# Linear attention on one core: the state update as two matmuls into a state of two halves, with one bank for numerators

### What does this kernel compute?

```python
qf = jax.nn.elu(q) + 1.0
kf = jax.nn.elu(k) + 1.0
def step(carry, inp):
    state, z = carry
    q_s, k_s, v_s = inp
    state = state + k_s[..., :, None] * v_s[..., None, :]
    z = z + k_s
    num = jnp.einsum('bhe,bhed->bhd', q_s, state)
    den = jnp.einsum('bhe,bhe->bh', q_s, z)[..., None] + EPS
    return ((state, z), num / den)
```

### What does the change do?

The upper keys multiply the upper and the lower values in one matmul of 256 columns, into two neighbouring parts of the state; lower keys by upper values go to the second part. The state then takes two PSUM banks, the numerators keep one. VectorE makes the lower state in two operations (first part minus its upper copy, then plus the second part). In the lists, D1 now stands between C13 and U11, C23 between U20 and U21, D3 between U32 and U33; on ScalarE O10, O20, O21 and, in the first tile, O01 come earlier.

```diff
 ORDER_PE = """
-... U10 C13 U11 D1 J30 ...
+... U10 C13 D1 U11 J30 ...
-U20 U21 C23 D2 Z22 U22 ...
+U20 C23 U21 D2 Z22 U22 ...
-C00' T0' C01' U32 U33 D3 J11' ...
+C00' T0' C01' U32 D3 U33 J11' ...
 ORDER_ACT = """
-... L22 X23 N12 A12 O10 L23 X24 A13 O11 ...
+... L22 X23 O10 N12 A12 L23 X24 A13 O11 ...
-... S34 H1' A22 N22 H2' O20 X33 L32 H3' A23 X34 L33 N23 O21
+... S34 H1' O20 A22 N22 H2' X33 L32 H3' O21 A23 X34 L33 N23
 START_ACT = """
-w16 A03 X14 N03 L14 S20 O01 w17 w18 K1 N10
+w16 A03 X14 O01 N03 L14 S20 w17 w18 K1 N10
-START_ROUND = (job_bank("D", 0), job_bank("T", 1), job_bank("J", 2, 0), NB, NB + 1)
-START_BANK = {job: START_ROUND[i % (NB + 2)] for i, job in enumerate(START_JOBS[:12])}
+START_ROUND = (job_bank("D", 0), job_bank("T", 1), job_bank("J", 2, 0), NB)
+START_BANK = {job: START_ROUND[i % (NB + 1)] for i, job in enumerate(START_JOBS[:12])}
 LAST_PE = """
-... U10 C13 U11 D1 J30 ... U20 U21 C23 D2 ...
+... U10 C13 D1 U11 J30 ... U20 C23 U21 D2 ...
-        Vh, Vl = at(132, "Vh", [P, NCH, KV * HD], F32R), at(148, "Vl", [P, NCH, KV * HD], F32R)
+        St = at(209, "St", [P, HD])
+        V_parts = at(132, "V_parts", [P, 3, NCH, KV * HD], F32R)
+        Vh, Vl = V_parts[:, 0], V_parts[:, 2]
-        pnum = [ctx.enter_context(nc.psum_tensor(f"pnum{i}", [P, G * CH], F32)) for i in range(2)]
-        pst = ctx.enter_context(nc.psum_tensor("pst", [P, KV * HD], F32))
+        pnum = ctx.enter_context(nc.psum_tensor("pnum", [P, G * CH], F32))
+        pst = [ctx.enter_context(nc.psum_tensor(f"pst{i}", [P, KV * HD], F32)) for i in range(2)]
+        def state_part(g, i):
+            return pst[g // 2][:, (2 * (g % 2) + i) * HD:(2 * (g % 2) + i + 1) * HD]
                     elif kind == "Z":
-                        for k, (a, b) in enumerate(((Kth, Vh), (Kth, Vl), (Ktl, Vh))):
-                            last = nc.tensor.matmul(pst[:, hd], a[:, c, :], b[:, c, hd], start=False, stop=(k == 2),
-                                                    skip_group_check=True)
-                        last.then_inc(state_done, 1)
+                        both = pst[g // 2][:, 2 * (g % 2) * HD:2 * (g % 2 + 1) * HD].rearrange("p (s e) -> p s e", s=2)
+                        nc.tensor.matmul(both, Kth[:, c, :], V_parts[:, 0:3:2, c, hd], start=False, stop=False,
+                                         skip_group_check=True)
+                        nc.tensor.matmul(state_part(g, 1), Ktl[:, c, :], Vh[:, c, hd], start=False, stop=True,
+                                         skip_group_check=True).then_inc(state_done, 1)
                     elif kind == "U":
-                        num = pnum[u % 2][:, :].rearrange("p (h t) -> p h t", h=G)
+                        num = pnum[:, :].rearrange("p (h t) -> p h t", h=G)
-                        pe.wait_ge(num_free, upto(m, d, NU, u - 2))
+                        pe.wait_ge(num_free, upto(m, d, NU, u - 1))
@@ ScalarE
-                        nc.scalar.activation(Sh[u % 2][:, :], pst[:, g * HD:(g + 1) * HD], ACT.Copy).then_inc(s_hi, 1)
+                        nc.scalar.activation(Sh[u % 2][:, :], state_part(g, 0), ACT.Copy).then_inc(s_hi, 1)
@@ VectorE
                     elif kind == "N":
                         dve.wait_ge(s_hi, upto(m, d, NU, u))
-                        nc.vector.tensor_tensor(Sl[u % 2][:, :], pst[:, g * HD:(g + 1) * HD], f32(Sh[u % 2][:, :]),
-                                                ALU.subtract).then_inc(s_lo, 1)
+                        dve.wait_ge(unit_done, upto(m, d, NU, u - 2))
+                        dve.wait_ge(state_done, upto(m, d, NU, u - 1))
+                        nc.vector.tensor_tensor(St[:, :], state_part(g, 0), f32(Sh[u % 2][:, :]),
+                                                ALU.subtract).then_inc(s_cut, 1)
+                        dve.wait_ge(s_cut, upto(m, d, NU, u))
+                        nc.vector.tensor_tensor(Sl[u % 2][:, :], state_part(g, 1), St[:, :],
+                                                ALU.add).then_inc(s_lo, 1)
```

More of the change, by code:

```diff
@@ L44 @@
 ORDER_PE = """
-J21 U03 C11 C12 Z10 J22 J23 J24 Z11 U10 C13 U11 D1 J30 Z12 J31 C20 U12 Z13 C21 T2 U13 J32 J33 Z20 J34 Z21 C22
-U20 U21 C23 D2 Z22 U22 J00' Z23 T3 U23 C30 J01' Z30 C31 C32 J02' J03' U30 J04' Z31 U31 V0' Z32 J10' Z33 C33 V1'
-C00' T0' C01' U32 U33 D3 J11' J12' Z00' U00' J13' Z01' J14' U01' V2' V3' C02' C03' Z02' J20' D0' Z03' T1' U02'
+J21 U03 C11 C12 Z10 J22 J23 J24 Z11 U10 C13 D1 U11 J30 Z12 J31 C20 U12 Z13 C21 T2 U13 J32 J33 Z20 J34 Z21 C22
+U20 C23 U21 D2 Z22 U22 J00' Z23 T3 U23 C30 J01' Z30 C31 C32 J02' J03' U30 J04' Z31 U31 V0' Z32 J10' Z33 C33 V1'
+C00' T0' C01' U32 D3 U33 J11' J12' Z00' U00' J13' Z01' J14' U01' V2' V3' C02' C03' Z02' J20' D0' Z03' T1' U02'
 C10'
@@ L51 @@
 ORDER_ACT = """
-O02 A10 X20 S21 O03 L20 A11 N11 X21 L21 S22 S23 X22 S24 L22 X23 N12 A12 O10 L23 X24 A13 O11 L24 S30 N13 S31 X30
-A20 N20 O12 K2 X31 A21 O13 L30 L31 S32 S33 N21 X32 H0' S34 H1' A22 N22 H2' O20 X33 L32 H3' A23 X34 L33 N23 O21
+O02 A10 X20 S21 O03 L20 A11 N11 X21 L21 S22 S23 X22 S24 L22 X23 O10 N12 A12 L23 X24 A13 O11 L24 S30 N13 S31 X30
+A20 N20 O12 K2 X31 A21 O13 L30 L31 S32 S33 N21 X32 H0' S34 H1' O20 A22 N22 H2' X33 L32 H3' O21 A23 X34 L33 N23
 O22 L34 S00' K3 N30 O23 A30 X00' S01' A31 N31 L00' X01' S02' L01' S03' A32 X02' O30 L02' S04' X03' N32 O31 L03'
@@ L146 @@
 START_JOBS = [e[:3] for e in START["PE"] if e[0] in "JVTD"]
-START_ROUND = (job_bank("D", 0), job_bank("T", 1), job_bank("J", 2, 0), NB, NB + 1)
-START_BANK = {job: START_ROUND[i % (NB + 2)] for i, job in enumerate(START_JOBS[:12])}
-START_BANK.update({("T", 0, 0): START_ROUND[2], ("J", 1, 2): START_ROUND[1], ("J", 1, 3): NB + 1, ("J", 1, 4): START_ROUND[0]})
+START_ROUND = (job_bank("D", 0), job_bank("T", 1), job_bank("J", 2, 0), NB)
+START_BANK = {job: START_ROUND[i % (NB + 1)] for i, job in enumerate(START_JOBS[:12])}
+START_BANK.update({("J", 1, 2): START_ROUND[1], ("J", 1, 3): START_ROUND[2], ("J", 1, 4): START_ROUND[0]})
 START_BANK.update({job: job_bank(*job) for job in START_JOBS[-3:]})
@@ L184 @@
 LAST_PE = """
-J21 U03 C11 C12 Z10 J22 J23 J24 Z11 U10 C13 U11 D1 J30 Z12 J31 C20 U12 Z13 C21 T2 U13 J32 J33 Z20 J34 Z21 C22
-U20 U21 C23 D2 Z22 U22 Z23 T3 U23 C30 Z30 C31 C32 U30 Z31 U31 Z32 C33 U32 Z33 U33 D3
+J21 U03 C11 C12 Z10 J22 J23 J24 Z11 U10 C13 D1 U11 J30 Z12 J31 C20 U12 Z13 C21 T2 U13 J32 J33 Z20 J34 Z21 C22
+U20 C23 U21 D2 Z22 U22 Z23 T3 U23 C30 Z30 C31 C32 U30 Z31 U31 Z32 C33 U32 Z33 U33 D3
 """
@@ L314, in phases @@
         psc = [ctx.enter_context(nc.psum_tensor(f"psc{i}", [P, G * CH], F32)) for i in range(2)]
-        pnum = [ctx.enter_context(nc.psum_tensor(f"pnum{i}", [P, G * CH], F32)) for i in range(2)]
-        pst = ctx.enter_context(nc.psum_tensor("pst", [P, KV * HD], F32))
-        jobs_at = pj + pnum
+        pnum = ctx.enter_context(nc.psum_tensor("pnum", [P, G * CH], F32))
+        pst = [ctx.enter_context(nc.psum_tensor(f"pst{i}", [P, KV * HD], F32)) for i in range(2)]
+        jobs_at = pj + [pnum]
+        def state_part(g, i):
+            return pst[g // 2][:, (2 * (g % 2) + i) * HD:(2 * (g % 2) + i + 1) * HD]
         free = sorted(range(NB), key=lambda i: max(k for k, e in enumerate(JOBS) if not e[3] and job_bank(*e[:3]) == i))
-        banks = [pj[free[0]], psc[0], psc[1], pj[free[1]], pj[free[2]], pnum[0], pnum[1], pst]
+        banks = [pj[free[0]], psc[0], psc[1], pj[free[1]], pj[free[2]], pnum, pst[0], pst[1]]
         py, pt, ph = [banks[0], banks[3]], [banks[i][:, :].rearrange("p (c t) -> p c t", c=DC) for i in (2, 1)], banks[4:]
@@ L330, in phases @@
         xa_hi, xa_lo = sem("xa_hi"), sem("xa_lo")
-        s_hi, s_lo = sem("s_hi"), sem("s_lo")
+        s_hi, s_cut, s_lo = sem("s_hi"), sem("s_cut"), sem("s_lo")
         cs_in = sem("cs_in")
@@ L662, in body @@
                         pe.wait_ge(s_lo, upto(m, d, NU, u))
-                        for k, (a, b) in enumerate(((Kth, Vh), (Kth, Vl), (Ktl, Vh))):
-                            last = nc.tensor.matmul(pst[:, hd], a[:, c, :], b[:, c, hd], start=False, stop=(k == 2),
-                                                    skip_group_check=True)
-                        last.then_inc(state_done, 1)
+                        both = pst[g // 2][:, 2 * (g % 2) * HD:2 * (g % 2 + 1) * HD].rearrange("p (s e) -> p s e", s=2)
[3 more added lines that the diff above has]
+                                         skip_group_check=True).then_inc(state_done, 1)
                     elif kind == "U":
-                        num = pnum[u % 2][:, :].rearrange("p (h t) -> p h t", h=G)
+                        num = pnum[:, :].rearrange("p (h t) -> p h t", h=G)
                         ah, al, sh, sl = Ah[u % 2], Al[u % 2], Sh[u % 2], Sl[u % 2]
-                        pe.wait_ge(num_free, upto(m, d, NU, u - 2))
-                        if where == "start" and u < 2:
-                            released(m, start_job_before(NB + u, len(START_JOBS)))
+                        pe.wait_ge(num_free, upto(m, d, NU, u - 1))
```

(10 more changed lines are left out.)

### What does the profiler show before the change?

The page is one execution under the profiler, slowest core; times in us unless marked ns, Lnnn a source line. Parts: engine busy times, 40 slices in busy tenths (PEclk is TensorE's granted clock), DMA queues, the critical chain, the costliest instruction groups (busy, mean ns, idle before and its releaser), DMA issues.

```text
span 2291.6 us, 32686 instructions
## 1 busy us (share of the span) xinstructions
PE 2252.7 (98%) x10226; PEld 1823.5 (80%) x10226; DVE 1827.2 (80%) x2479; ACT 1276.8 (56%) x2285; POOL 1128.0 (49%) x1007
## 2 busy tenths in 40 slices
PE   9899999999999999999999999999999999999998
PEld 7677878787878786788888778888888888888887
DVE  7877787868686868888888897787888788868877
ACT  7666666667676767243444555554445544554543
POOL 5766676767676867455544733322342133303321
PEclk9999999999999999999999999999999999999999
DMA  4111111102020115777778532323223322222323
GB/s 154 41 67 42 66 51 50 66 35 74 28 74 32 69 65 180 263 264 253 238 261 269 171 129 71 109 88 111 88 88 101 111 88 93 93 81 83 104 62 102
DMA packets 132710, 252.87 MB, mean 110 GB/s; under 512 B 44576, under 2 KB 45344, under 8 KB 122880
## 3 DMA queue, kind: packets, MB, share of 16 engines
q1 hardware_dynamic: 132608, 251.60, 33.0%
HBM read 188.11 MB, written 63.44 MB: 110 GB/s over the span
## 4 chain that ended last, share of the span: by engine, by line
PE 70%; issue 11%; POOL 10%; DVE 6%; ACT 2%; DMA 1%; POOLq 0%; SPq 0%; ACTq 0%; DVEq 0%
PE pj L626 16%; PE pj L709 11%; PE pnum L709 6%; PE pj L723 5%; PE psc L709 5%; PE pst L709 4%; PE psc L723 4%; PE pj L636 3%; PE pnum L723 3%; PE psc L657 3%; PE pnum L677 3%; PE pnum L680 3%; PE pst L723 2%; POOL fa L1415 1%; POOL fb L1416 1%
## 5 line engine op out<-in xcount | busy, mean ns | idle before, releaser
L1445 POOL TENSOR_TENSOR wcs<-wcr 128x256 f32<-128x256 f32 x64 | 67.8, 1060 | 514.6 <-DVE wcl L1187 506.0
L1482 POOL TENSOR_TENSOR tb<-tb,sinb 128x512 f32<-128x512 f32 x160 | 223.4, 1397 | 81.7 <-ACT tb L1007 81.5
L1485 POOL TENSOR_TENSOR Ql<-tb,Qh 128x512 fp32r<-128x512 f32 x128 | 172.5, 1350 | 64.1 <-ACT Qh L1016 64.1
L547 PE MATMUL pj<-woh,oh 128*128 128x512 f32 x512 | 201.7, 394 | 0.1
L626 PE MATMUL pj<-xah,wqh 128*128 128x512 f32 x500 | 198.8, 398 | 1.9 <-DVE Kf L1322 1.2
L547 PE MATMUL pj<-woh,ol 128*128 128x512 f32 x512 | 199.6, 390 | 0.0
L547 PE MATMUL pj<-wol,oh 128*128 128x512 f32 x512 | 199.3, 389 | 0.0
L626 PE MATMUL pj<-xal,wqh 128*128 128x512 f32 x500 | 195.5, 391 | 0.0
L626 PE MATMUL pj<-xah,wql 128*128 128x512 f32 x500 | 195.3, 391 | 0.0
L1310 DVE TENSOR_TENSOR pj<-pj,cosb 128x512 f32<-128x512 f32 x156 | 108.5, 696 | 71.9 <-ACT tb L1007 71.2
L709 PE MATMUL pj<-xch,wch 128*128 128x512 f32 x384 | 150.9, 393 | 5.8 <-DVE xcl L1193 3.7
(11 more groups left out here) (287 smaller groups left out, 7133.8 us busy)
## 6 DMA issues: line engine op xcount, KB each, us to landing
num_scratch<-no SPq DMA_DIRECT2D x128, 256.0 KB, 2.4
nt<-num_scratch SPq DMA_DIRECT2D x32, 1024.0 KB, 5.4
rb<-rden_scratch SPq DMA_DIRECT2D x32, 1024.0 KB, 6.4
wdr<-wd_scratch SPq DMA_DIRECT2D x128, 256.0 KB, 3.3
wcr<-in_wg SPq DMA_DIRECT2D x64, 256.0 KB, 2.8
wcr<-in_wu SPq DMA_DIRECT2D x64, 256.0 KB, 3.1
xst<-in_xT SPq DMA_DIRECT2D x34, 256.0 KB, 3.8
xr<-in_x SPq DMA_DIRECT2D x32, 256.0 KB, 5.6
```

The costliest lines, as they stand in the source:

```text
L547: last = nc.tensor.matmul(py[s][:, :], a[s][:, h, :], b[:, h, :], start=(h == 0 and i == 0), stop=(h == H - 1 and i == 2))
L1482: nc.gpsimd.tensor_tensor(tb[c][:, :], tb[c][:, :], sinb[:, :], ALU.mult).then_inc(sin_done, 1)
L1485: nc.gpsimd.tensor_tensor(Ql[g % 2][:, c, :], (tb[c] if c else Kf)[:, :], f32(Qh[g % 2][:, c, :]), ALU.subtract).then_inc(lo_done, 1)
```

### What were the times without the change?

| | before |
|---|---|
| median of 3 runs | 2295.4 us (2294.45 to 2296.11) |
| profiled execution | 2293.33 us, span 2291.6 us |
| TensorE busy, whole span | 2252.7 us (98%) |
| VectorE / ScalarE / GpSimd busy | 1827.2 (80%) / 1276.8 (56%) / 1128.0 us (49%) |
| TensorE busy from 130 to 830 us | 694.96 of 700 us |
| VectorE / ScalarE / GpSimd busy there | 531.54 / 473.22 / 493.17 us |

### What did the forecast say?

TensorE, busy 694.96 of 700 us, was taken to bound the changed stretch. From 2295.4 us: 11.9 saved, 7 for copy waits, 1 for start and last tile, 1.5 off for the rest; about 2290 us, range 2280 to 2302.

### Did it help?

The kernel now needs 0.65% more time.

| | before | after |
|---|---|---|
| median | 2294.93 us (4 runs) | 2308.99 us (2305.06 to 2313.03, 4 runs) |
| ratio, 95% interval | | 1.0065 (1.0052 to 1.0077) |
| span of the profiled execution | 2291.6 us | 2303.3 us |
| TensorE busy, whole span | 2252.7 us | 2246.2 us |
| VectorE busy, whole span | 1827.2 us | 1867.8 us |

A forecast was written before the change was run, and what follows sets the result against it.

The forecast's parts named there:

- The start: First tile, four banks for the first jobs: together with the last tile, perhaps another 1 us or so of cost.
- The saving: State updates on TensorE: one of three matmuls goes, about 0.093 us each, 11.9 us over 128 updates.
- the doubled width: State update's remaining upper-key matmul, twice as wide: should still hide behind the weight load, so no cost.
- the whole saving falls on the engine that sets the end: Changed stretch, 130 to 830 us: TensorE bounds it, so its 11.9 us saved shorten the kernel unless new waits intervene.
- The waits for the copies: TensorE waiting for ScalarE's numerator copies, one bank: 0.9 us a tile together, 7 us over eight tiles.
- old waits and VectorE together: Sum's last term, minus 1.5 us: an old TensorE wait absorbs part of new ones; VectorE counted 0 to 2 us.
- The second subtraction: Lower state on VectorE: 128 more operations of 0.28 us, 36 us in all, counted as 0 to 2 us.
- the prediction's strongest adverse case: Late lower states while ScalarE copies queue: two more half-microsecond waits a tile, kernel 2301 us; chance of slower 0.25.

### Why was the prediction wrong?

**The main cause.** The change gives up PSUM banks in order to save matmuls, and the waits for the banks that are left cost about twice what the matmuls bring. Each part put alone into the kernel before: four banks for the first jobs where five were, 7.8 us slower; one bank for numerators with the moved orders, 9.6 us slower; a second operation on VectorE for the lower state, 4.8 us slower; two matmuls in place of three, 8.3 us faster. That is 13.9 us slower in sum, and the change measured 14.9 us; the parts leave the sum open by some 6 us, so how close the two are is in part luck.

**The start was the first step that failed.** The prediction priced the first tile with four banks and the last tile together at 1 us and did not look at which job follows which in a bank. With four in turn, the query projection J12 gets the bank of the key projection J10, whose keys leave VectorE only at 43.91 us; TensorE stands still for 5.21 us from 38.8 us on, and twice more for 2.0 and 2.7 us. With five banks J12 got that of J03 and began at 38.71 us. Behind the long wait TensorE's granted clock was 0.53 from 44 to 48 us, close to 1.2 GHz, and its matmuls started 0.43 us apart where 0.227 us is usual. So the first state update came 7.25 us late. The Trainium skill, "TensorE: Matmul & The Clock Gate", section "What's actually happening", has the clock of an idle TensorE at 1.2 GHz and of a busy one at 2.4. The two spacings agree nearly: 512 columns would take an estimated 0.427 and 0.213 us. The low clock is not all loss against the kernel before, which has its own stretch at 0.50 from 65 to 71 us, behind a wait of 3.2 us; in the change 6.6 of the 7.25 us were left at the second tile. The full tiles gave nothing back: with four banks alone the kernel was 10.2 us late at tile 1 and still at tile 6.

**The saving was right on TensorE, and too large for the kernel.** Said was 0.093 us for each of 128 updates, 11.9 us, with the doubled width free. Measured was 0.11 us each up to the start of the next job (0.28 to 0.17), which then takes 0.02 us longer. So some 0.09 us stay, an estimated 11 us of TensorE's time. With the third matmul left out and none widened the next job took no longer: the doubled width was nearly free, not quite. The Trainium skill, "TensorE: Matmul & The Clock Gate", section "Back-to-back issue gap", says that the spacing in a stream of weight loads and matmuls is set by both. By the formula in section "LDWEIGHTS" of that page of the Trainium skill a load of 128 columns is an estimated 128/1.2 = 107 ns. The trace agrees up to the next job's start: an update streams 384 columns before and after, and lost the distance of one load, 0.11 us. But with two matmuls in place of three and nothing else changed, which is 14 us less for TensorE, the kernel gained 8.3 us: TensorE, being earlier, met waits that others set, such as 0.42 us for GpSimd's lower queries ahead of the scores of unit 30. That the whole saving falls on the engine that sets the end was a wrong step too: TensorE was 99% busy, but the others were only just ahead of it.

**The waits for the copies were named at the right places, and their consequence was missed.** The prediction had 0.25 us at unit 13 (0.29 measured), 0.2 to 0.5 at unit 33 (0.62) and 0.3 at unit 21 (0.41): 0.9 us a tile against 1.46 with unit 11's 0.14, of which unit 22's old wait for scores took back 0.49. The prediction's sum took off 1.5 us, net, for old waits and VectorE together; no row stood behind that figure. What it did not follow is what unit 33 holds up. ScalarE may overwrite the upper scores only when unit 33 has read them; unit 33 is 1.0 us later because the denominators of head 3 (D3) were put ahead of it, and then waits for the copy of unit 32. VectorE thus starts the scores of the next tile's unit 01 later, its wait for them growing from 0.47 to 1.85 us, has no gap until the lower state of unit 01, and TensorE comes to that update 1.02 us later in each tile. Before, the lower state was 1.05 us ahead of TensorE; D3 ahead of unit 33 used that up. With one numerator bank and the moved orders but one subtraction, 0.6 us of the wait were there; the second subtraction adds 0.32. Filling TensorE's wait with D3 moved the wait to VectorE.

**The second subtraction** was priced at 0 to 2 us; alone it cost 4.8 us (0.11 to 0.31%). Alone it did not act as the prediction's strongest adverse case had it, with late lower states in every tile: the trace of that run has no such recurring wait, and loses 2.9 us in the first tile, which later tiles mostly absorb, and 1.9 us where the output projection goes on to the second block of tokens. With the copies it came nearer to that case, in the one wait a tile at update 01. The wait at the projection, 1.99 us in the changed kernel, appears in all four traces with two subtractions and in none without. TensorE waits there for VectorE's cast of the Hadamard matrix, and begins 0.10 us behind it; with the second subtraction alone VectorE was 2.5 us late there when TensorE was only 0.6 us late. It is the loss behind the first stage, for which the prediction had no term.

**What stays open.** The four parts were measured alone, and the moved orders never without the single bank. With five banks lent back in the changed kernel only some 4.8 of the 7 to 8 us came back, and its interval and the changed kernel's overlap a little. In the traces the first state update was 5.3 us earlier than with four banks, and 1.6 us of it went in one job that then ran at half the clock (0.57 granted from 58 to 62 us, 1.00 in the same job with four). Why the clock fell there and not with four, behind the same wait of 2.7 us, is open. So is why two operations of VectorE last half a microsecond longer ahead of update 01.

### What carries over to other kernels?

Price a PSUM bank before trading it: write down which job meets which in each bank, and when the older one's last reader is through, above all in the first tile, where chains are longest; here a pause of 5.2 us was also followed by half the clock. A buffer that goes from two to one needs, between neighbours on the busy engine, the reader's time plus its place in the reader's own list. And when a gap is filled by moving a job forward, follow whom the displaced job keeps waiting: here D3 filled 1.0 us on TensorE and used up the 1.05 us by which VectorE's chain had been ahead. An operation added to an engine with slack on average is paid for where that engine has none, here at the end of the stage.

### What did the runs show of the hardware?

Two narrow float32 matmuls of 256 and 128 columns took 0.17 us from first start to the next job, three of 128 columns 0.28 us, for the same 384 columns; behind the wide one the next job took 0.02 us longer. Two operations on VectorE of 0.28 us, of which the second needs the first, started 0.32 us apart (509.34 and 509.66). After a wait of 5.2 us TensorE ran at half its clock, and for how long differed between executions: the granted clock from 30 to 70 us was 0.91 in the profiled execution of the changed kernel and 0.83 with four banks alone, whose first update came 9.85 us late instead of 7.25; in the kernel before it was 0.94, with a stretch at 0.50 behind a wait of 3.2 us. A wait of 2.7 us was followed by half the clock in one trace and by the full clock in another. That may be part of why the changed kernel's four runs spread over 8 us and the first four of the kernel before over less than 2; it is not shown.
